# A masked-attention layer on one core: start, first tile, last tile and finish regrouped

**Profile.** The page is one execution under the profiler, slowest core; times in us unless marked ns, Lnnn a source line. Parts: engine busy times, 40 slices in busy tenths (PEclk is TensorE's granted clock), DMA queues, the critical chain, the costliest instruction groups (busy, mean ns, idle before and its releaser), DMA issues.

```text
span 822.6 us, 16982 instructions
## 1 busy us (share of the span) xinstructions
PE 803.1 (98%) x5224; PEld 727.7 (88%) x5224; DVE 657.5 (80%) x1373; ACT 338.8 (41%) x593; POOL 253.7 (31%) x295
## 2 busy tenths in 40 slices
PE   6999899999999999999999999999999999999996
PEld 5898799999999999899999999999999999999986
DVE  3777678889888888888888888888898888888864
ACT  1441344444444334444444433444444343444451
POOL 0003143323233333333223333333323333333220
PEclk9999999999999999999999999999999999999999
DMA  7211787677878787787878788786778788887731
GB/s 223 77 51 39 212 259 226 217 219 229 226 216 236 230 252 237 214 240 210 232 208 234 225 248 249 228 234 216 222 217 224 215 236 249 240 235 220 219 84 33
DMA packets 152965, 170.32 MB, mean 207 GB/s; under 512 B 46832, under 2 KB 128880, under 8 KB 152944
## 3 DMA queue, kind: packets, MB, share of 16 engines
q1 hardware_dynamic: 152944, 170.06, 71.3%
HBM read 100.80 MB, written 69.21 MB: 207 GB/s over the span
## 4 chain that ended last, share of the span: by engine, by line
PE 94%; DVE 2%; DMA 2%; SPq 1%; ACT 1%; issue 1%; POOL 0%; POOLq 0%; DVEq 0%; ACTq 0%
PE ps L433 31%; PE ps L435 31%; PE ps L434 31%; DMA x_in<-in_x_dram 1%; PE ps L457 1%; SPq L262 0%; PE ps L553 0%; DMA score<-spare 0%; DMA spare<-turned 0%; DVE kt_lo L761 0%; DVE pt_lo L860 0%; ACT score L653 0%; ACT pt_hi L664 0%; DVE turned L853 0%; SPq L299 0%
## 5 line engine op out<-in xcount | busy, mean ns | idle before, releaser
L373 POOL TENSOR_SCALAR score<-adj_in 128x1024 f32<-128x1024 uint8 x128 | 135.6, 1060 | 517.0 <-DVE pt_lo L860 408.9
L664 ACT ACTIVATE pt_hi<-score 128x512 fp32r<-128x512 f32 x248 | 156.3, 631 | 327.7 <-PE ps L435 319.2
L433 PE MATMUL ps<-val,pt_hi 128*128 128x256 f32 x1024 | 286.3, 280 | 4.1 <-DVE pt_lo L860 4.1
L435 PE MATMUL ps<-val,pt_lo 128*128 128x256 f32 x1024 | 284.7, 278 | 0.0
L434 PE MATMUL ps<-val,pt_hi 128*128 128x256 f32 x1024 | 284.1, 277 | 0.0
L823 DVE CUSTOM_DVE_ANT_0 score<-ps,score 128x512 f32<-128x512 f32 x256 | 173.7, 679 | 89.6 <-PE ps L435 87.3
L433 PEld LDWEIGHTS ps<-val,pt_hi 128*128 128x128 f32 x1024 | 192.5, 188 | 16.4 <-DVE pt_lo L860 5.3
L433 PE MATMUL ps<-kt_hi,mt_hi 128*128 128x512 f32 x512 | 203.0, 396 | 0.0
L435 PE MATMUL ps<-kt_hi,mt_lo 128*128 128x512 f32 x512 | 202.6, 396 | 0.0
L434 PEld LDWEIGHTS ps<-val,pt_hi 128*128 128x128 f32 x1024 | 193.2, 189 | 10.5
L434 PE MATMUL ps<-kt_lo,mt_hi 128*128 128x512 f32 x512 | 201.8, 394 | 0.0
(11 more groups left out here) (88 smaller groups left out, 587.7 us busy)
## 6 DMA issues: line engine op xcount, KB each, us to landing
spare<-turned SPq DMA_DIRECT2D x124, 512.0 KB, 3.8
score<-spare SPq DMA_DIRECT2D x496, 128.0 KB, 3.9
adj_in<-in_adj_dram SPq DMA_DIRECT2D x64, 256.0 KB, 4.4
x_in<-in_x_dram SPq DMA_DIRECT2D x8, 512.0 KB, 3.8
m_in<-in_L_gnn_masked_x_dram SPq DMA_DIRECT2D x64, 64.0 KB, 3.3
fin_in<-in_L_gnn_masked_x_dram SPq DMA_DIRECT2D x32, 128.0 KB, 3.5
fin_in<-in_x_dram SPq DMA_DIRECT2D x32, 128.0 KB, 4.5
out_dram<-y SPq DMA_DIRECT2D x32, 128.0 KB, 3.4
```

The source lines that it names most:

```text
L373: gp.tensor_scalar(score[par][:, cols], adj_in[:, cols], -1.0, MASKED, ALU.add, ALU.mult).then_inc(bias_ready, 1)
L433: pe.matmul(o, w_hi, m_hi, start=start, stop=False, skip_group_check=True)
L435: return pe.matmul(o, w_lo, m_hi, start=False, stop=stop, skip_group_check=True)
L664: act.activation(by_squares(pt_hi[g % 2][:]), transposed(par, g, is_last(i, par)), ACT.Copy).then_inc(pt_hi_ready, 1)
```

**Timings so far.**

| | before |
|---|---|
| median of 3 runs | 823.33 us |
| the profiled execution: its own time / its span | 824.39 / 822.6 us |
| TensorE matmul (PE) busy | 803.1 us (98%) |
| VectorE (DVE) busy | 657.5 us (80%) |
| ScalarE (ACT) busy | 338.8 us (41%) |
| GpSimd (POOL) busy | 253.7 us (31%) |
| chain that ended last, by engine | PE 94%, DVE 2%, DMA 2%, SPq 1%, ACT 1%, issue 1% |
| mean granted TensorE clock | 0.994 |
| `spare<-turned`, 512 KB: median issue to landing | 3.8 us (x124) |
| `score<-spare`, 128 KB: the same | 3.9 us (x496) |
| `adj_in`, 256 KB: the same | 4.4 us (x64) |

**Reference program.**

```python
# x, masked_x: (4096, 256) f32; adj: (4096, 4096) bool; W*: (256, 256), Wes: (256, 1)
lQ, lK, lV = masked_x @ Wlq, x @ Wlk, x @ Wlv + blv
x_bar = mean(x, axis=0)
gQ, gK, gV = masked_x @ Wgq, x_bar @ Wgk, x_bar @ Wgv + bgv
es, eV = masked_x @ Wes, masked_x @ Wev + bev
local = where(adj, lQ @ lK.T / 16, -1e9); glob = gQ @ gK.T / 16
m = max(max(local, axis=1), glob, es)
le, ge, ee = exp(local - m), exp(glob - m), exp(es - m)
den = sum(le) + ge + ee
res = (le @ lV + ge * gV + ee * eV) / den
out = layernorm(x + maximum(res, masked_x))
```

**Modification.** The loads, transposes and copies of the start come in another order; TensorE transposes the identity 14 times ahead of x; the global key is multiplied into Wgq by VectorE; the first tile and the last have blocks 0 and 1 turned by TensorE and pieces 1 to 3 by squares; `load_m(0)` and the turning of its rows come later; each tile's first adjacency load is issued ahead of its trips through DRAM; the last tile's finish is split in two, with blocks 6 and 7 summed in a bank of their own.

```diff
+            load_x(0, 0, 0)
+            sp.dma_start(raw["wlv"][:], rows_by_chunk(wlv)).then_inc(wv_loaded, 16)
             sp.dma_start(raw["wlq"][:], rows_by_chunk(wlq)).then_inc(wlq_loaded, 16)
             sp.dma_start(raw["wlk"][:], rows_by_chunk(wlk)).then_inc(wlk_loaded, 16)
-            load_x(0, 0, 0)
-            load_m(0)
...
             load_x(1, 1, 0)
...
+            sp.wait_ge(xt_ready, 1)
+            load_x(2, 0, 1)
...
+            load_m(0)
...
-                    put_out(pi, ppar, 0)
-                    put_out(pi, ppar, 1)
-                    take_back(pi, ppar, 0)
...
                 next_adj(i, par, 0)
+                if turns and is_last(pi, ppar):
+                    for n in range(turns):
+                        put_out(pi, ppar, n)
+                        take_back(pi, ppar, n)
+                else:
+                    for n in range(turns):
+                        put_out(pi, ppar, n)
+                        if n > 0:
+                            take_back(pi, ppar, n - 1)
...
@@ tensor
+            for _ in range(WARM_UP):
+                last = pe.transpose(ps[:, O_BANK, 0:P], ident[:], ident[:])
...
             x_transpose(0, 0, 0)
+            values(0, 0, range(0, SUB // 2))
+            transpose_weight(raw["wlq"], M_BANK).then_inc(prep_pe, 1)
+            transpose_weight(raw["wlk"], M_BANK + 1).then_inc(prep_pe, 1)
+            values(0, 0, range(SUB // 2, SUB))
             pe.wait_ge(prep_dve, DVE_WT)
...
             x_transpose(1, 1, 0)
-            values(0, 0)
             pe.wait_ge(prep_dve, DVE_A)
             keys(0, 0)
...
-                    transpose_weight(raw["wgq"], M_BANK)
                     pe.wait_ge(prep_dve, DVE_MEAN)
-                    for oc in range(C):
+                    for bank, name in ((O_BANK, "wgk"), (O_BANK + 1, "wgv")):
                         for cc in range(C):
-                            pe.matmul(ps[:, 4, oc:oc + 1], raw["wgk"][:, cc, oc * P:(oc + 1) * P],
-                                      xmean[:, cc, 0:1], start=(cc == 0), stop=(cc == C - 1))
+                            last = pe.matmul(ps[:, bank, 0:D], xmean[:, cc, :], raw[name][:, cc, :],
+                                             start=(cc == 0), stop=(cc == C - 1))
...
+def by_tensor_engine(i, par, g):
+    return at_an_end(i, par) and g < EDGES[1]
...
+def pieces_in_turn(i, par):
+    return (1, 2, 3, 0) if at_an_end(i, par) else (0, 1, 2, 3)
...
@@ vector
-            turn_masked_x(0)
-            split_masked_x(0, 0)
-            split_masked_x(0, 1)
             with dve.Fori(0, BLOCKS // 2 - 1) as i:
...
             v_add(BLOCKS - 1)
+            turn_masked_x(0)
+            split_masked_x(0, 0)
+            split_masked_x(0, 1)
             v_lo(BLOCKS - 1)
...
+                    for cc in range(C):
+                        rows = raw["wgq"][:, cc, :]
+                        step(dve.tensor_tensor_reduce(rows, rows, ps[:, O_BANK, 0:D], SCALE, 0.0, ALU.mult,
+                                                      ALU.add, raw["we"][:, cc, D:D + 1]))
...
+            def first_part_of_last(i, par):
...
+                dve.tensor_tensor(fin_in[:, 0, :], fin_in[:, 0, :], fin_in[:, 1, :],
+                                  ALU.add).then_inc(rows_added, 1)
...
+                dve.wait_ge(pv_done, BLOCKS * t + JOINED)
+                dve.tensor_tensor(acc[:], ps[:, O_BANK + par, 0:D], own[:], ALU.add).then_inc(o_added, 1)
...
+                dve.scalar_tensor_tensor(acc[:], acc[:], rden[:], fin_in[:, 1, :], ALU.mult,
+                                         ALU.add).then_inc(o_used, 1)
+            def rest_of_last(i, par):
...
+                dve.wait_ge(pv_done, BLOCKS * (t + 1))
+                dve.scalar_tensor_tensor(acc[:], ps[:, J_BANK, 0:D], rden[:], acc[:], ALU.mult,
+                                         ALU.add).then_inc(res_ready, 1)
...
+                dve.tensor_tensor(acc[:], acc[:], fin_in[:, 0, :], ALU.max).then_inc(fin_used, 1)
```

More of the change, by code:

```diff
@@ L29 @@
 MOVES = 16 * QUADS
+LAST_EXPS = (0, 1, 3, 4)
+LAST_TURNS = (1, 3, 5)
 SPLIT_LAG = 5
 VALUE_LAG = 6
+JOINED, J_BANK = 6, 2
 SCALE = D ** -0.5
@@ L38 @@
 S_BANK, T_BANK, O_BANK, M_BANK, E_BANK = 0, 0, 4, 6, 6
+FIRST_T_BANK = 5
 S_BANKS = 4
@@ L64, in is_last, with is_first, at_an_end, turned_pieces @@
     return isinstance(i, int) and (i, par) == (PAIRS - 1, 1)
+def is_first(i, par):
+    return isinstance(i, int) and (i, par) == (0, 0)
+def at_an_end(i, par):
+    return is_first(i, par) or is_last(i, par)
+def by_tensor_engine(i, par, g):
+    return at_an_end(i, par) and g < EDGES[1]
+def pieces_in_turn(i, par):
+    return (1, 2, 3, 0) if at_an_end(i, par) else (0, 1, 2, 3)
+def turned_pieces(i, par):
+    return (1, 2, 3) if at_an_end(i, par) else (0, 1, 2, 3)
+def turned_so_far(i, par, g):
+    return g + 1 if is_first(i, par) else EDGES[1] + g + 1
 def behind(i, par, j, lag):
@@ L108, in gnn_resnorm @@
         gv = sb("gv", [P, D], F32)
-        small = sb("small", [P, 16], F32)
+        small = sb("small", [P, 20], F32)
         neg_max = [small[:, k:k + 1] for k in range(2)]
@@ L163, in gnn_resnorm @@
         wv_loaded = sem("wv_loaded")
+        b_loaded = sem("b_loaded")
+        wk_copied = sem("wk_copied")
+        warmed = sem("warmed")
         wg_loaded = sem("wg_loaded")
@@ L206, in gnn_resnorm @@
         own_ready = sem("own_ready")
+        o_added = sem("o_added")
+        rows_added = sem("rows_added")
         o_used = sem("o_used")
@@ L240, in half, with transposed @@
             return slice(h * HALF, (h + 1) * HALF)
-        def transposed(par, g, by_pe):
+        def transposed(i, par, g, by_pe):
             if by_pe:
-                return by_squares(ps[:, T_BANK + g % 2, :])
+                return by_squares(ps[:, FIRST_T_BANK if is_first(i, par) else T_BANK + g % 2, :])
             piece, n = divmod(g, BLOCKS // PIECES)
@@ L277, in _ @@
             sp.dma_start(bgv_all[:], one_row(bgv).to_broadcast([P, D])).then_inc(wg_loaded, 16)
-            with sp.Fori(0, BLOCKS // 2 - 1) as i:
+            load_m(0)
+            with sp.Fori(0, BLOCKS // 2 - 2) as i:
                 for par in range(2):
-                    sp.wait_ge(xt_ready, 2 * i + par + 1)
-                    load_x(2 * i + par + 2, par, i)
+                    sp.wait_ge(xt_ready, 2 * i + par + 2)
+                    load_x(2 * i + par + 3, 1 - par, i)
+            sp.wait_ge(xt_ready, BLOCKS - 2)
+            load_x(BLOCKS - 1, 1, 0)
             def load_adj(t, h):
@@ L287, in _, with put_out, take_back @@
                 load_adj(0, h)
-            def put_out(i, par, piece):
-                sp.wait_ge(turned_ready, PIECES * (2 * i + par) + piece + 1)
+            def put_out(i, par, n):
+                piece = turned_pieces(i, par)[n]
+                sp.wait_ge(turned_ready, PIECES * (2 * i + par) + n + 1)
                 sp.dma_start(spare[par, piece], turned[:, piece].rearrange("p b r -> p (b r)")
                              ).then_inc(written[piece], 16)
-            def take_back(i, par, piece):
+            def take_back(i, par, n):
+                piece = turned_pieces(i, par)[n]
                 sp.wait_ge(written[piece], 16 * (2 * i + par + 1))
@@ L313, in tile @@
                 oi, opar = back(i, par, 3)
-                turns = exists(pi) and not is_last(pi, ppar)
-                if turns:
-                    put_out(pi, ppar, 0)
-                    put_out(pi, ppar, 1)
-                    take_back(pi, ppar, 0)
[L319 to L322, removed]
-                next_adj(i, par, 0)
+                turns = len(turned_pieces(pi, ppar)) if exists(pi) else 0
+                next_adj(i, par, 0)
+                if turns and is_last(pi, ppar):
[7 more added lines that the diff above has]
+                            take_back(pi, ppar, n - 1)
                 if exists(fi):
@@ L329, in tile @@
                     sp.dma_start(fin_in[:, 1, :], x_tiles[t - 2]).then_inc(fin_loaded, 16)
-                if turns:
-                    take_back(pi, ppar, 3)
+                if turns and not is_last(pi, ppar):
+                    take_back(pi, ppar, turns - 1)
                 next_adj(i, par, 1)
@@ L445, in _ @@
             pe.wait_ge(consts_ready, 2)
[L446 to L449, removed]
+            for _ in range(WARM_UP):
+                last = pe.transpose(ps[:, O_BANK, 0:P], ident[:], ident[:])
+            last.then_inc(warmed, 1)
             def x_transpose(b, par, i):
@@ L459, in x_transpose, with values @@
                 last.then_inc(xt_ready, 1)
-            def values(b, par):
+            def values(b, par, chunks=range(SUB)):
                 pe.wait_ge(xs_ready, b + 1)
                 at_least(pe, v_summed, b)
-                for a in range(SUB):
+                for a in chunks:
                     o = ps[:, O_BANK + a // 2, (a % 2) * D:(a % 2 + 1) * D]
@@ L470, in values @@
```

(181 more changed lines are left out.)

10 lines of the change are left out of this document (4 added, 6 removed).

**Effect.** New time over old: 1.0161, so slower.

The changed kernel takes 837.0 us (836.56 to 837.92, 4 runs) against 823.75 us: ratio 1.0161, 95% interval 1.0149 to 1.0173, 13.3 us slower. The forecast was 810.8.

What follows compares the result with a forecast made beforehand. TensorE was taken to bound the kernel (busy 98% of the span). Savings 5.0 + 0.3 + 3.3 + 2.7 + 0.6 + 1.6 = 13.5 us, less 1.0 kept back, gave 12.5, so 810.8 us, range 806.5 to 816.5.

Steps and rivals of the forecast that it cites:

- the loop over tiles keeps its work: Loop over tiles: work unchanged, so only a shorter TensorE queue or fewer stalls at the ends were counted.
- End: Last tile: eight groups of transposes become two, each 0.45 us; 2.7 us saved if pieces 2 and 3 return in time.
- a shorter stall: End of the kernel: spread exps save about half of a 1.3 us stall, 0.6 us.
- 1.0 kept back: 1.0 us taken off the summed saving for late pieces at the end and a falling clock at the start.
- Start: Kernel start: with x first, keys begin near 15 us instead of 20.07; 5.0 us saved.
- First tile: TensorE's idle 1.07 and 1.71 us and low clocks' 1.7 go, its transposes cost 0.9: about 3.3 us saved.
- Global key: Loses 1 us of transposes and narrow matmuls; turning masked rows before the last keys' low part costs 0.7: 0.3 saved.
- Finish: After the last matmul: the joined finish drops one addition and the wait for the tile before, about 1.6 us saved.
- The rival: Adjacency load delays piece 0 by 0.6 us per tile: 18 us lost, about 829 us; chance of slower 0.05.

**Why the prediction was wrong.**

The kernel came out 13.3 us slower where 12.5 us faster was forecast. The main cause is where the tiles of the value matmuls lie in SBUF; the second is a load that came late at the end. Neither was in the sum.

- **Main cause: "the loop over tiles keeps its work", so nothing was put down for it.** The work is the same, its speed is not. The diff widens a small tile from 16 to 20 columns, and with it every tile declared later starts 32 bytes further in each partition, among them the weights that TensorE loads for the value matmuls. One value matmul follows the other after 118.5 ns instead of 114.8 at full clock, and the loop takes 698.00 us instead of 686.38. Widening that tile alone in the kernel before cost 11.4 us; giving it its 16 columns back in the changed kernel, with the new columns in a tile declared last, gave 12.1 back (824.9 us). Moving only the weights and the two tiles behind them by 32 bytes cost 7.7 us, moving all the others and not these 2.1.
- **End: "2.7 saved, if pieces 2 and 3 are back in time", 0.6 more from a shorter stall, and 1.0 kept back for late pieces and the clock at the start.** From the last score matmul to the last value matmul the kernel took 9.12 us more. The step that failed is the condition, and with it what else stands in that queue: the load of the finish rows of the tile before is issued behind three trips through DRAM, each store waited for, and VectorE, which takes its work in order, waited 9.24 us for them with the last tile's low parts behind, so TensorE stood still for 8.93 us. Then it worked 4.6 us at half clock. Loading these rows behind the first return brought the time to 829.16 us. Of what is left, 29.3 us in this stretch against 26.9 before, the pieces' own late return has most: TensorE still waited 4.4 us.
- **Start: 5.0 forecast, 3.46 measured.** x was transposed at 4.56 us as forecast; the size missed, since TensorE idled 2.27 us while x was split and then ran at half clock from about 8.7 to 12.1 us. In the trace of the kernel with the adjacency load put back the same wait of 2.27 us was followed by a full clock, and from its end to the first keys it took 6.81 us instead of 8.40: the half clock is about the whole miss.
- **First tile: 3.3 forecast, 3.27 measured.** Right: the hole of 2.8 us and the half clock behind it are gone. (The forecast's own terms, 2.8 and 1.7 less 0.9, make 3.6.)
- **Global key: 0.3 forecast, none measured.** The stretch of scores with its matmuls is 1.05 us shorter, as forecast. But from the first keys to the first scores the kernel takes 49.00 us instead of 47.93: TensorE waits 0.87 us for the second block's split of x, a wait that the forecast did not have, and 0.24 for the masked rows' low part, where 0.7 was forecast.
- **Finish: 1.6 forecast, 1.63 measured.** Right.
- **The rival, 829 us by the adjacency load ahead of the stores.** The side was right, the mechanism was not: with that load put back the kernel still took 835.07 us at 118.5 ns. No piece came late for TensorE in the loop. What came late were the finish rows: VectorE waited for them in ten of 30 tiles, and once, by 0.98 us, TensorE with it.

The Trainium skill, page "TensorE: Matmul & The Clock Gate", section "Back-to-back issue gap", says that in a stream the spacing of matmuls is set by weight load and matmul together. The traces are in keeping with it, but no run here takes the two apart: with 256 columns the place shows clearly (114.8 or 118.5 ns), with 512 hardly (232.3 or 232.8). The Trainium skill's page "SBUF — State Buffer", section "Operand start alignment", makes any multiple of the element size a legal start and says of its rule "This is about legality, not speed"; here both starts were legal and the time differed by 11 us.

What stays open: which rule makes a place good, and by what mechanism. With the weights (`pt_hi`) at byte 202688 of the partition a value matmul took 113.8 to 115.1 ns in four kernels; at 202720 117.3 to 118.5 in five, at 202624 119.2, at 202560 118.0 (there most other tiles moved too). So neither the offset modulo 64 nor that modulo 128 decides alone. Whether the place against the values' tile does wasn't tried, nor were pt_hi and pt_lo moved without the two tiles behind them. At the end, in stretches with a DMA share of 0.00 to two digits, the spacing was 115.6 ns in the kernel before and 118.2 with the small tile widened, which speaks against DMA traffic as the means. In the loop, at those places where VectorE, ScalarE and GpSimd all stood idle, it was 115.7 and 118.3 ns, so they don't make most of it either.

**What to carry to other kernels.**

When a loop slows down with its instructions, waits and clock unchanged, compare the spacing of its matmuls and then the start of each tile: a few columns added to a scratch tile can move the operands of the hottest loop. Declare new scratch last, and try two or three places for the weights of a loop that TensorE bounds. When a queue is reordered, follow every transfer behind the moved ones to its reader, and ask what stands behind that reader in its engine.

**What the runs showed of the hardware that was not expected.**

- Matmuls of 256 columns with freshly loaded 128x128 weights ran 114 to 119 ns apart by where the weights and the two tiles behind them start in SBUF, also where the other engines and the DMA queues stood idle (115.7 or 118.3 ns, 115.6 or 118.2): 3 to 4% on these matmuls, up to 1.4% on the kernel.
- Moves of these tiles by +32, -64 and -128 bytes from their place in the kernel before all cost 8 to 13 us.
- After the hole at the end, the granted clock stayed at 0.50 until 824.45 us, though TensorE had begun again at 819.89.
- After the same wait of 2.27 us at the start the granted clock fell to 0.50 in four traces of kernels with the changed start, and stayed at 1.00 in a fifth.
